# A scatter of expert rows that waits for its predecessor only where both may hold the same token

## The chip, the cores and the metric

The kernel runs on one core of a Trainium2 chip. The metric is device time in microseconds (us), the median of three timed runs.

## The reference

A gated cross-attention is followed by a mixture of experts, in fp32; 4 sequences of 512 tokens, 512 features. Cut to what matters:

```python
x = x + tanh(g_xattn[0]) * attention(layernorm(x), ctx)     # softmax over 512 keys, projections of 128
h = layernorm(x).reshape(2048, 512)
w = sigmoid(h @ Wg.T);  top2 of (w + bias);  weights normalised over the two
g = silu(h @ W1[e]) * (h @ W3[e]) * weight[e]               # 8 experts, 256 wide
out = g @ W2[e]                                             # summed over a token's two experts
x = x + tanh(g_ffn[0]) * out
```

With the reference's inputs the top two send 368, 1214, 1280 and 1234 tokens to experts 0, 1, 2 and 5, and none to the other four.

## The kernel before, in words

The attention goes batch by batch (four batches) and leaves x in `out` and the normalised rows in `xn_dram`, in HBM. Then come the experts, in 39 blocks of 128 rows, each of one expert. 39 is what the worst routing could need, so the last blocks can be empty; the rows that a block lacks point to pad rows behind the 2048 tokens. The blocks are listed on the chip in three parts, each as soon as enough batches are routed: part 0 has blocks 0 to 7, part 1 blocks 8 to 15, part 2 blocks 16 to 38. Within a part they stand by expert. With the reference's inputs the experts of the blocks are

```
part 0:  0 1 1 1 1 2 2 2
part 1:  0 1 1 1 2 2 2 2
part 2:  0 1 1 1 2 2 2 5 5 5 5 5 5 5 5 5 5, then six empty blocks
```

A block goes through five engines:

- GpSimd (POOL) copies the block's token numbers (L1062) and issues an indirect DMA that gathers its rows from `xn_dram` into one of four buffers (L1065). `gather(j + 4)` waits for `g_ready` of block j.
- TensorE (PE) transposes the rows (L1221), multiplies by W1 and W3 (`hidden`, L1317), transposes the gated result (`turn_g`, L1327) and multiplies by W2 (`project_out`; from block 13 on L1342 to L1347, with operands split in two). It runs one block ahead with `hidden`. Blocks 14 to 37 are in a loop of four blocks.
- ScalarE (ACT) applies silu (L920), copies the transposed rows (L849) and copies the output from PSUM into one of two buffers `y_sb` (`evacuate_y`, L926), after the scatter two blocks before has landed.
- VectorE (DVE) gates (L669), splits operands (L586, L676 to L681), and makes the lists of the blocks (`take_blocks`, L578 and L579). It reads a block's expert number into a register with `value_load` (L662), as PE does (L1225).
- POOL copies the token numbers for the scatter (L1070) and issues an indirect DMA that adds the 128 rows to `out` (L1076).

A token stands in two blocks, of different experts, and a scatter with an add reads the row and writes it. So in the kernel before each scatter waits until all before it have landed: one semaphore `y_added`, 16 a scatter. On POOL the order is written out: `both(j)` is `gather(j + 4)`, then `scatter(j)`. The last four scatters have no gather beside them.

Of the kernel before, what the change touches and what calls it, by code (L numbers as in the profile page):

```python
# [26 lines left out]
I32 = mybir.dt.int32  # L27
ALU = mybir.AluOpType
# [3 lines left out]
P = 128  # L32
# [12 lines left out]
BLOCKS = (TOPK * TOKENS + E * (P - 1)) // P  # L45
# [17 lines left out]
def gated_xattn_moe(nc, x_rows, x_cols, ctx_cols, wqk, bqk, wg, w13, w2, router_bias, gates, xn_dram, out):  # L63
    ctx = ExitStack()
    with ctx:
        def sb(name, shape, dt=F32):
            return ctx.enter_context(nc.sbuf_tensor(name, shape, dt))

        def sem(name):
            return ctx.enter_context(nc.semaphore(name))  # L70
# [15 lines left out]
        ones = sb("ones", [P, P], F32R)  # L86
        token_id = sb("token_id", [P, NB * T])
        pad_row = sb("pad_row", [P, 1])
        col_e = sb("col_e", [P, 1])
        col_e_i = sb("col_e_i", [P, 1], I32)  # L90
        col_lb = sb("col_lb", [P, 1])
        col_lb_i = sb("col_lb_i", [P, 1], I32)
# [4 lines left out]
        def parts(tensor, *sizes):  # L97

            ends = [sum(sizes[:i + 1]) for i in range(len(sizes))]
            return [tensor[:, end - size:end] for size, end in zip(sizes, ends)]  # L100
# [16 lines left out]
        y_sb, gl, glT, _ = parts(plain_ops, 2 * N, 2 * F, 2 * P, 2 * P)  # L117
        y_sb = y_sb.rearrange("p (u n) -> p u n", u=2)
# [25 lines left out]
        turned = sb("turned", [P, 4 * KN * P])  # L144
        xnT, xgT = (v.rearrange("p (u k m) -> p u k m", u=2, k=KN) for v in parts(turned, 2 * KN * P, 2 * KN * P))
        _, wqk_sb, zero_rows = parts(turned, 2 * KN * P, KC * 2 * D, N)
        wqk_sb = wqk_sb.rearrange("p (k d) -> p k d", k=KC)

# [36 lines left out]
        sel = sb("sel", [P, BLOCKS])  # L185
# [2 lines left out]
        silu_warm = sb("silu_warm", [P, 1])  # L188
        scatter_tok = sb("scatter_tok", [P, 2], I32)
        blk_e = sb("blk_e", [1, BLOCKS], I32)  # L190

        xg = probs_xg[:].rearrange("p (g c) -> p g c", g=GATHERS)

# [32 lines left out]
        ps_blk = ps_r[0:1, 384:384 + BLOCKS]  # L226
# [11 lines left out]
        const_pool, const_ready, zeros_ready, gate_ready = sem("const_pool"), sem("const_ready"), sem("zeros_ready"), sem("gate_ready")  # L238
# [17 lines left out]
        sel_ready, slots_done, slots_ready = sem("sel_ready"), sem("slots_done"), sem("slots_ready")  # L256

        xg_loaded = [sem(f"xg_loaded{i}") for i in range(GATHERS)]
        y_added = sem("y_added")
        gather_tok_ready, scatter_tok_ready = sem("gather_tok_ready"), sem("scatter_tok_ready")  # L260
        w13_hi_ready, w13_raw_read, w13_lo_ready = sem("w13_hi_ready"), sem("w13_raw_read"), sem("w13_lo_ready")
        w2_hi_ready, w2_raw_read, gT_hi_ready = sem("w2_hi_ready"), sem("w2_raw_read"), sem("gT_hi_ready")
# [19 lines left out]
        def batches(eng, step):  # L282

            step(0, True, False)
            with eng.Fori(1, NB - 1) as b:
                step(b, False, False)
            return step(NB - 1, False, True)
# [23 lines left out]
        def _(sp):  # L311
# [78 lines left out]
            sp.wait_ge(weights_stored, 16 * (NB - 2))  # L390
            sp.wait_ge(last_weights_stored, 16 * 2)
            sp.wait_ge(pads_stored, 48)
            sp.wait_ge(y_added, 16 * BLOCKS)


        @block.vector
        def _(dve):
            steps = [0]

            def then(ins):  # L400

                steps[0] += 1
                ins.then_inc(dve_step, 1)
                wait_step(steps[0])

            def wait_step(n):
                dve.wait_ge(dve_step, base[0] + n)
# [4 lines left out]

            base = [0]

            dve.wait_ge(const_pool, 5)
            then(nc.vector.tensor_scalar(col_e_i[:], col_p_i[:], 4, None, ALU.logical_shift_right))
            then(nc.vector.tensor_scalar(col_lb_i[:], col_p_i[:], LB - 1, None, ALU.bitwise_and))
            then(nc.vector.tensor_copy(col_e[:], col_e_i[:]))
            then(nc.vector.tensor_copy(col_lb[:], col_lb_i[:]))
            then(nc.vector.tensor_scalar(block_full[:], col_lb[:], float(P), float(P), ALU.mult, ALU.add))  # L420
            then(nc.vector.tensor_scalar(block_any[:], col_lb[:], float(P), 1.0, ALU.mult, ALU.add))
# [153 lines left out]
            def take_blocks(part):  # L575
                lo, hi, _ = PARTS[part]
                dve.wait_ge(slots_done, part + 1)
                nc.vector.tensor_scalar(slot_tok[:, lo:hi], ps_slot[:, lo:hi], pad_row[:, 0:1], None, ALU.add)  # L578
                nc.vector.tensor_copy(blk_e[:, lo:hi], ps_blk[:, lo:hi]).then_inc(slots_ready, 1)  # L579
                dve.wait_ge(slots_ready, part + 1)  # L580

            def turn_low(j, par):
# [183 lines left out]
        def _(act):  # L766
# [155 lines left out]
            def evacuate_y(j, par, first=False):  # L922
                act.wait_ge(y_done, j + 1)
                if not first:
                    act.wait_ge(y_added, 16 * (j - 1))
                nc.scalar.copy(y_sb[:, par, :], ps_a[par][:]).then_inc(y_ready, 1)  # L926

            def slot(s, u):
# [32 lines left out]
        def _(pool):  # L961
            def own_wait():

                pool.nop(nofuse=True)

            nc.gpsimd.iota(iota_f[:], [[1, P]], base=0, channel_multiplier=0,
                           allow_small_or_imprecise_dtypes=True).then_inc(const_pool, 1)
            nc.gpsimd.iota(token_id[:], [[P, NB * T]], base=-TOKENS, channel_multiplier=1,
                           allow_small_or_imprecise_dtypes=True).then_inc(const_pool, 1)
            nc.gpsimd.iota(pad_row[:], [[1, 1]], base=TOKENS, channel_multiplier=1,  # L970
                           allow_small_or_imprecise_dtypes=True).then_inc(const_pool, 1)
            nc.gpsimd.iota(col_p_i[:], [[1, 1]], base=0, channel_multiplier=1).then_inc(const_pool, 1)
            nc.gpsimd.memset(neg_half[:], -0.5).then_inc(const_pool, 1)
            nc.gpsimd.memset(zero_rows, 0.0).then_inc(zeros_ready, 1)
            pool.wait_ge(const_pool, 5)

            def normalise_probs(b, i):
                pool.wait_ge(rinv_ready, T * b + i + 1)
# [79 lines left out]
            def gather(j, buf, rows, first=False):  # L1058
                if not first:
                    pool.wait_ge(g_ready, j - GATHERS + 1)  # L1060
                    own_wait()
                nc.gpsimd.tensor_copy(gather_tok[:, buf:buf + 1], slot_tok[:, bass.ds(j, 1)]).then_inc(gather_tok_ready, 1)  # L1062
                pool.wait_ge(gather_tok_ready, j + 1)
                own_wait()
                nc.gpsimd.indirect_dma_start(xg[:, buf, :], None, xn_dram[0:rows, :],  # L1065
                                             bass.IndirectOffsetOnAxis(ap=gather_tok[:, buf:buf + 1], axis=0)
                                             ).then_inc(xg_loaded[buf], 16)

            def scatter(j, par, rows, first=False):
                nc.gpsimd.tensor_copy(scatter_tok[:, par:par + 1], slot_tok[:, bass.ds(j, 1)]).then_inc(scatter_tok_ready, 1)  # L1070
                pool.wait_ge(scatter_tok_ready, j + 1)
                pool.wait_ge(y_ready, j + 1)
                if not first:
                    pool.wait_ge(y_added, 16 * j)
                own_wait()
                nc.gpsimd.indirect_dma_start(out[0:rows, :], bass.IndirectOffsetOnAxis(ap=scatter_tok[:, par:par + 1], axis=0),  # L1076
                                             y_sb[:, par, :], None, compute_op=ALU.add).then_inc(y_added, 16)

            def rows_there(part):

                batches_in = PARTS[part][2]
                pool.wait_ge(slots_ready, part + 1)
                for h in range(2):
                    pool.wait_ge(xn_stored[h], 16 * batches_in)
                    pool.wait_ge(x2_stored[h], 16 * batches_in)
                pool.wait_ge(weights_stored, 16 * (NB - 2))
                if batches_in > NB - 2:
                    pool.wait_ge(last_weights_stored, 16 * (batches_in - (NB - 2)))
                if batches_in < NB:
                    return batches_in * L  # L1090
                pool.wait_ge(pads_stored, 48)
                return TOKENS + P

            def both(j, u, rows):
                gather(j + GATHERS, u % GATHERS, rows)
                scatter(j, u % 2, rows, isinstance(j, int) and j == 0)

            def run(lo, hi, rows):

                peeled = (hi - lo) % GATHERS if hi - lo >= 2 * GATHERS else hi - lo  # L1100
                for j in range(lo, lo + peeled):
                    both(j, j, rows)
                if lo + peeled < hi:
                    with pool.Fori(lo + peeled, hi - GATHERS + 1, GATHERS) as j:
                        for u in range(GATHERS):
                            both(j + u, lo + peeled + u, rows)
# [4 lines left out]
                normalise_probs(0, i)  # L1111
            batches(pool, step)
            rows = rows_there(0)
            both(0, 0, rows)
            run(1, PARTS[0][1] - GATHERS, rows)
            rows = rows_there(1)
            run(PARTS[0][1] - GATHERS, PARTS[1][1] - GATHERS, rows)
            rows = rows_there(2)
            run(PARTS[1][1] - GATHERS, BLOCKS - GATHERS, rows)
            for j in range(BLOCKS - GATHERS, BLOCKS):  # L1120
                scatter(j, j % 2, TOKENS + P)
# [3 lines left out]
        def _(pe):  # L1125
# [65 lines left out]
            def list_blocks(part):  # L1191

                lo, hi, _ = PARTS[part]
                pe.wait_ge(sel_ready, part + 1)
                nc.tensor.matmul(ps_slot[:, lo:hi], table[:], sel[:, lo:hi], start=True, stop=True)
                nc.tensor.matmul(ps_blk[:, lo:hi], col_e[:], sel[:, lo:hi], start=True, stop=True).then_inc(slots_done, 1)

            def attend(b, t, last=False):

# [246 lines left out]
```

## Time and profile before

| | us |
|---|---|
| timed runs | 375.32, 377.68, 380.17 |
| median | 377.68 |
| profiled execution, first to last instruction | 373.7 |

Busy shares of that span: PE 89%, POOL 53%, DVE 50%, ACT 40%. A timeline row has the start in us from the span's start, the duration in us, the engine, the line, the operation, what it writes and reads, and in brackets the idle time of the engine ahead of it with what ended that. A DMA issue of POOL shows the time that POOL spends on it, not the transfer.

### The profile page before, as it was taken

What the parts mean: (1) busy time and instruction counts of PE and PEld (TensorE: products, weight loads), DVE (VectorE), ACT (ScalarE), POOL (GpSimd) and SP (SyncE); (2) the same over time, 40 slices, a digit from 0 to 9 for tenths busy, and PEclk for the clock granted to TensorE, in tenths of its full rate; (3) what the DMA queues carried; (4) which work ended last, traced back from release to release, by engine and by line L of the source; (5) the groups of instructions that cost most, each with busy time, mean ns of one, the idle gap of its engine ahead of it and who ended that gap; (6) DMA issues with size and microseconds to landing.
All of it is one profiled execution on the core that took longest, in us unless ns stands there. A gap on an engine that the chain in (4) does not pass through costs nothing.

```text
span 373.7 us, 6150 instructions
## 1 busy us (share of the span) xinstructions
PE 330.9 (89%) x1566; PEld 237.0 (63%) x1567; DVE 188.5 (50%) x485; ACT 149.3 (40%) x266; POOL 198.6 (53%) x288
## 2 busy tenths in 40 slices
PE   4689999798999999999999989998999989999800
PEld 1255768575867745667767767776776767677500
DVE  2377647967695558754894283333333323333200
ACT  2665663554343445653824422322322232233100
POOL 1735851763543734866674665555554655555231
PEclk9999999897899689999999999999999999999975
DMA  6999378149707450554536445455456545554332
GB/s 208 386 407 430 120 231 332 57 119 357 311 0 265 135 169 23 122 85 89 93 78 116 84 89 90 87 107 93 88 102 106 91 89 110 95 95 93 56 56 28
DMA packets 21762, 53.16 MB, mean 142 GB/s; under 512 B 3728, under 2 KB 3760, under 8 KB 20848
## 3 DMA queue, kind: packets, MB, share of 16 engines
q0 software_dynamic: 8800, 20.64, 30.0%
q1 hardware_dynamic: 12944, 32.31, 23.6%
q8 instruction: 8, 0.13, 0.1%
q14 instruction: 10, 0.08, 0.1%
HBM read 33.74 MB, written 19.21 MB: 142 GB/s over the span
## 4 chain that ended last, share of the span: by engine, by line
DMA 40%; PE 23%; DVE 13%; issue 11%; POOL 5%; ACT 3%; POOLq 1%; SPq 1%; DVEq 1%; ACTq 0%
DMA out<-plain_ops,scatter_tok 34%; PE ps_e L1317 6%; PE ps_a L1213 4%; DMA rows_sb<-x_rows 3%; PE ps_e L1213 2%; DMA xT_sb<-x_cols 2%; PE ps_e L1131 2%; PE ps_e L1142 2%; PE ps_a L1337 2%; DVE hots L549 2%; DVE split_ops L445 1%; POOL scatter_tok L1070 1%; DMA probs_xg<-xn_dram,gather_tok 1%; PE ps_t L1221 1%; POOL probs_xg L1065 1%
## 5 line engine op out<-in xcount | busy, mean ns | idle before, releaser
L1076 POOL DMA_INDIRECT out<-plain_ops,scatter_tok x39 | 65.1, 1669 | 67.9 <-DMA out<-plain_ops,scatter_tok 45.2
L669 DVE SCALAR_TENSOR_TENSOR plain_ops<-plain_ops,probs_xg,ps_e 128x256 f32<-128x256 f32 x39 | 18.7, 480 | 83.0 <-ACT plain_ops L920 79.7
L1065 POOL DMA_INDIRECT probs_xg<-xn_dram,gather_tok x39 | 42.2, 1081 | 30.8 <-POOL gather_tok L1062 30.8
L926 ACT COPY plain_ops<-ps_a 128x512 f32<-128x512 f32 x39 | 22.9, 587 | 80.2 <-DMA out<-plain_ops,scatter_tok 65.6
L1317 PE MATMUL ps_e<-w,split_ops 128*128 x137 | 38.4, 396 | 0.0
L920 ACT ACTIVATE plain_ops<-ps_e 128x256 f32<-128x256 f32 x39 | 14.9, 383 | 56.3 <-PE ps_e L1317 56.3
L1317 PE MATMUL ps_e<-w_hi,split_ops 128*128 x78 | 36.9, 481 | 0.0
L1317 PE MATMUL ps_e<-split_ops 128*128 x136 | 35.2, 337 | 0.0
L1213 PE MATMUL ps_a<-split_ops 128*128 128x512 f32 x96 | 31.5, 469 | 2.7 <-ACT split_ops L791 2.4
L1062 POOL COPY gather_tok<-slot_tok 128x1 int32 (+1 forms) x39 | 31.5, 807 | 3.9 <-DVE blk_e L579 3.6
L1317 PEld LDWEIGHTS ps_e<-split_ops 128*128 128x128 f32 x136 | 25.6, 189 | 5.4 <-issue 1.2
L1342 PE MATMUL ps_a<-w,plain_ops 128*128 x52 | 26.8, 598 | 2.2 <-DVE before L681 2.2
L1317 PEld LDWEIGHTS ps_e<-w,split_ops 128*128 128x128 f32 x137 | 25.6, 188 | 4.7 <-issue 0.3
L988 POOL TENSOR_TENSOR split_ops<-xT_sb,split_ops 128x512 fp32r<-128x512 f32 x16 | 20.1, 1279 | 15.6 <-ACT split_ops L798 15.6
L1213 PEld LDWEIGHTS ps_a<-split_ops 128*128 128x128 f32 x96 | 20.0, 215 | 12.3 <-issue 4.6
L586 DVE TENSOR_TENSOR split_ops<-ps_t,split_ops 128x512 fp32r<-128x512 f32 (+3 forms) x39 | 24.3, 623 | 4.3 <-ACT split_ops L849 3.4
L1221 PE MATMUL ps_t<-ident,probs_xg 128*128 128x128 f32 x156 | 24.5, 280 | 1.8 <-DMA probs_xg<-xn_dram,gather_tok 1.4
L1221 PEld LDWEIGHTS ps_t<-ident,probs_xg 128*128 128x128 f32 x156 | 18.8, 142 | 9.9 <-DMA probs_xg<-xn_dram,gather_tok 6.2
L1337 PE MATMUL ps_a<-w,plain_ops 128*128 x52 | 24.5, 593 | 0.0
L1317 PE MATMUL ps_e<-rows_sb,split_ops 128*128 x60 | 23.8, 397 | 0.0
L1213 PE MATMUL ps_e<-split_ops 128*128 128x512 f32 x96 | 23.1, 393 | 0.4 <-DVE rows_sb L465 0.4
L849 ACT CAST split_ops<-ps_t 128x512 fp32r<-128x512 f32 (+3 forms) x39 | 20.8, 533 | 6.1 <-PE ps_t L1221 4.7
(169 smaller groups left out, 679.9 us busy)
## 6 DMA issues: line engine op xcount, KB each, us to landing
w<-w SPq DMA_DIRECT2D x5, 2048.0 KB, 12.7
rows_sb<-x_rows SPq DMA_DIRECT2D x8, 512.0 KB, 4.6
xT_sb<-x_cols SPq DMA_DIRECT2D x4, 1024.0 KB, 7.4
out<-rows_sb SPq DMA_DIRECT2D x8, 512.0 KB, 2.9
xn_dram<-rows_sb SPq DMA_DIRECT2D x8, 512.0 KB, 4.8
plain_ops<-ctx_cols SPq DMA_DIRECT2D x4, 512.0 KB, 6.8
w<-w SPq DMA_DIRECT2D x2, 1024.0 KB, 9.7
probs_xg<-xn_dram,gather_tok POOLq DMA_INDIRECT x39, 3.5
```

Source lines behind the costliest of these rows:

```text
L586: nc.vector.tensor_tensor(xgT_lo[:, par, 0:n, :], ps_t[par][:, 0:n, :], xgT_hi[:, par, 0:n, :], ALU.subtract).then_inc(xgT_lo_ready, 1)
L849: last = nc.scalar.copy(xgT_hi[:, par, 0:n, :], ps_t[par][:, 0:n, :])
L926: nc.scalar.copy(y_sb[:, par, :], ps_a[par][:]).then_inc(y_ready, 1)
L988: nc.gpsimd.tensor_tensor(xT_lo[:, :, rows], xT_sb[:, :, rows], xT_hi[:, :, rows], ALU.subtract).then_inc(xT_lo_ready, 1)
L1062: nc.gpsimd.tensor_copy(gather_tok[:, buf:buf + 1], slot_tok[:, bass.ds(j, 1)]).then_inc(gather_tok_ready, 1)
L1065: nc.gpsimd.indirect_dma_start(xg[:, buf, :], None, xn_dram[0:rows, :], bass.IndirectOffsetOnAxis(ap=gather_tok[:, buf:buf + 1], axis=0)). ...
L1076: nc.gpsimd.indirect_dma_start(out[0:rows, :], bass.IndirectOffsetOnAxis(ap=scatter_tok[:, par:par + 1], axis=0), y_sb[:, par, :], None, c ...
L1213: mm = nc.tensor.matmul((ps_av_last if last else ps_av)[t][:], x_part[:, k, t * P:(t + 1) * P], p_part[:, k, :], start=(n == 0 and k == 0) ...
L1221: tr = nc.tensor.transpose(ps_t[buf % 2][:, k, :], xg[:, buf, k * P:(k + 1) * P], ident[:])
L1317: mm = nc.tensor.matmul(ps_e[par][:, columns], rows[:, par, k, :], w[:, bass.ds(e * width, width)], start=(n == 0), stop=(n == len(passes) ...
L1337: mm = nc.tensor.matmul(ps_a[par][:], glT[:, k, :], w2_raw[k][:, bass.ds(e * N, N)], start=(k == 0), stop=(k == KF - 1))
L1342: nc.tensor.matmul(ps_a[par][:], glT[:, 1, :], w2_raw[1][:, bass.ds(e * N, N)], start=True, stop=False)
```

## The change

A scatter waits for two things instead of one: for the scatter two blocks before (which used the same buffers), and for a number of landings of the other parity that is read from a table made on the chip. Where the preceding block has the same expert and is not empty, that number leaves the preceding scatter out; elsewhere, and at a part's first block, it is all before. `y_added` becomes two semaphores, one for each parity. VectorE makes the table with the lists of the blocks: a block's code is its expert plus one, zero for an empty block. POOL reads the number with `value_load`. The scatters 0 to 2 have constants, and the scratch for POOL's DMA descriptors is halved to 8192 bytes a partition.

```diff
-        y_added = sem("y_added")
+        y_added = [sem(f"y_added{i}") for i in range(2)]
+        order_ready = sem("order_ready")
...
-            then(nc.vector.tensor_copy(col_e[:], col_e_i[:]))
+            then(nc.vector.tensor_scalar(col_code[:], col_e_i[:], 1.0, None, ALU.add))
...
-                nc.vector.tensor_copy(blk_e[:, lo:hi], ps_blk[:, lo:hi]).then_inc(slots_ready, 1)
+                then(nc.vector.tensor_copy(code[:, lo:hi], ps_blk[:, lo:hi]))
+                nc.vector.tensor_scalar(blk_e[:, lo:hi], code[:, lo:hi], 1.0, -1.0, ALU.max, ALU.add).then_inc(slots_ready, 1)
+
+                later, sooner = slice(lo + 1, hi), slice(lo, hi - 1)
+                then(nc.vector.tensor_tensor(same[:, later], code[:, later], code[:, sooner], ALU.is_equal))
+                then(nc.vector.scalar_tensor_tensor(same[:, later], code[:, later], 1.0, same[:, later], ALU.min, ALU.mult))
+                if lo > 0:
+                    nc.vector.tensor_copy(other_landed[:, lo:lo + 1], all_before[:, lo:lo + 1])
+                nc.vector.scalar_tensor_tensor(other_landed[:, later], same[:, later], -16.0, all_before[:, later],
+                                               ALU.mult, ALU.add).then_inc(order_ready, 1)
...
-                    act.wait_ge(y_added, 16 * (j - 1))
+                    act.wait_ge(y_added[par], 8 * (j - par))
...
+            nc.gpsimd.iota(all_before[:, 1:BLOCKS], [[16, BLOCKS // 2], [0, 2]], base=16, channel_multiplier=0,
+                           allow_small_or_imprecise_dtypes=True).then_inc(const_pool, 1)
...
-            def scatter(j, par, rows, first=False):
+            def scatter(j, par, rows):
+
+                few = isinstance(j, int) and j < 3
+                if not few or j == 2:
+                    pool.wait_ge(y_added[par], 8 * (j - par))
+                if not few:
+                    others = pool.value_load(other_landed[0:1, bass.ds(j, 1)], min_val=16, max_val=16 * BLOCKS)
                 nc.gpsimd.tensor_copy(scatter_tok[:, par:par + 1], slot_tok[:, bass.ds(j, 1)]).then_inc(scatter_tok_ready, 1)
                 pool.wait_ge(scatter_tok_ready, j + 1)
                 pool.wait_ge(y_ready, j + 1)
-                if not first:
-                    pool.wait_ge(y_added, 16 * j)
+                if not few:
+                    pool.wait_ge(y_added[1 - par], others)
+                elif j > 0:
+                    pool.wait_ge(y_added[1 - par], 16)
                 own_wait()
...
-                                             y_sb[:, par, :], None, compute_op=ALU.add).then_inc(y_added, 16)
+                                             y_sb[:, par, :], None, compute_op=ALU.add).then_inc(y_added[par], 16)
...
             rows = rows_there(0)
+            pool.wait_ge(order_ready, 1)
             both(0, 0, rows)
             run(1, PARTS[0][1] - GATHERS, rows)
             rows = rows_there(1)
+            pool.wait_ge(order_ready, 2)
...
-                nc.tensor.matmul(ps_blk[:, lo:hi], col_e[:], sel[:, lo:hi], start=True, stop=True).then_inc(slots_done, 1)
+                nc.tensor.matmul(ps_blk[:, lo:hi], col_code[:], sel[:, lo:hi], start=True, stop=True).then_inc(slots_done, 1)
...
-    nc = bacc.Bacc("TRN2", target_bir_lowering=False, num_devices=1)
+    nc = bacc.Bacc("TRN2", target_bir_lowering=False, num_devices=1, dynamic_dma_scratch_size=8192)
```

## Rows read from the trace of the kernel before

**Rows 1.** The page, chain that ended last: shares of the span by line.

```profile
DMA out<-plain_ops,scatter_tok 34%; PE ps_e L1317 6%; PE ps_a L1213 4%; DMA rows_sb<-x_rows 3%; PE ps_e L1213 2%; DMA xT_sb<-x_cols 2%; PE ps_e L1131 2%; PE ps_e L1142 2%; PE ps_a L1337 2%; DVE hots L549 2%; DVE split_ops L445 1%; POOL scatter_tok L1070 1%; DMA probs_xg<-xn_dram,gather_tok 1%; PE ps_t L1221 1%; POOL probs_xg L1065 1%
```

**Rows 2.** Timeline of POOL, one step from scatter 24 to scatter 25.

```profile
289.65 1.61 POOL L1076 DMA_INDIRECT out<-plain_ops,scatter_tok  x1 [1.50 <-DMA out<-plain_ops,scatter_tok]
...
292.24 1.02 POOL L1065 DMA_INDIRECT probs_xg<-xn_dram,gather_tok  x1 [0.78 <-POOL gather_tok L1062]
293.27 0.19 POOL L1070 COPY scatter_tok<-slot_tok 128x1 int32 x1
295.00 1.60 POOL L1076 DMA_INDIRECT out<-plain_ops,scatter_tok  x1 [1.55 <-DMA out<-plain_ops,scatter_tok]
```

**Rows 3.** Source view of the scatter's line L1076: issue to landing.

```profile
DMA to landing us min/median/max: 4.4/4.6/6.3
```

**Rows 4.** Timeline of POOL: scatters of blocks 13, 33 and 38.

```profile
228.97 1.60 POOL L1076 DMA_INDIRECT out<-plain_ops,scatter_tok  x1 [1.52 <-ACT plain_ops L926]
...
338.12 1.60 POOL L1076 DMA_INDIRECT out<-plain_ops,scatter_tok  x1 [1.36 <-DMA out<-plain_ops,scatter_tok]
...
365.33 1.57 POOL L1076 DMA_INDIRECT out<-plain_ops,scatter_tok  x1 [3.57 <-DMA out<-plain_ops,scatter_tok]
```

**Rows 5.** Timeline of PE: L1347 of blocks 13, 14, 16, 17, 20, 21, 33.

```profile
222.71 0.40 PE L1347 MATMUL ps_a<-w,ones 128*128 x1
...
227.74 0.40 PE L1347 MATMUL ps_a<-w,ones 128*128 x1
...
237.78 0.40 PE L1347 MATMUL ps_a<-w,ones 128*128 x1
...
243.09 0.40 PE L1347 MATMUL ps_a<-w,ones 128*128 x1
...
257.43 0.66 PE L1221 MATMUL ps_t<-ident,probs_xg 128*128 128x128 f32 x4 [0.50 <-DMA probs_xg<-xn_dram,gather_tok]
...
259.27 0.40 PE L1347 MATMUL ps_a<-w,ones 128*128 x1
...
265.40 0.40 PE L1347 MATMUL ps_a<-w,ones 128*128 x1
...
330.50 0.40 PE L1347 MATMUL ps_a<-w,ones 128*128 x1
```

**Rows 6.** Timeline of POOL: a scatter that found everything there.

```profile
193.46 0.22 POOL L1070 COPY scatter_tok<-slot_tok 128x1 int32 x1
194.58 1.60 POOL L1076 DMA_INDIRECT out<-plain_ops,scatter_tok  x1 [0.90 <-POOL scatter_tok L1070]
```

**Rows 7.** Chain in order of time: VectorE's load and the operation behind it.

```profile
137.68 0.31 DVEq L662
...
138.32 0.42 DVE plain_ops L676
```

**Rows 8.** Source view of L662, VectorE's loads: whole run, then 280 to 282.5 us.

```profile
L662 DVEq TENSOR_LOAD <-blk_e x39: 300/313/951, 130.8 to 345.9; - x39
...
L662 DVEq TENSOR_LOAD <-blk_e x1: 951/951/951, 281.3 to 281.3; - x1
```

**Rows 9.** Timeline of POOL: a late gather, a stretched copy, the first gather's copy.

```profile
281.49 1.01 POOL L1065 DMA_INDIRECT probs_xg<-xn_dram,gather_tok  x1 [0.80 <-POOL gather_tok L1062]
...
164.04 2.62 POOL L1062 COPY gather_tok<-slot_tok 128x1 int32<-128x1 int32 x1
...
120.66 0.18 POOL L1062 COPY gather_tok<-slot_tok 128x1 int32<-128x1 int32 x1 [3.65 <-DVE blk_e L579]
```

**Rows 10.** The page, costliest groups: ScalarE's copies of the output (busy, mean ns).

```profile
L926 ACT COPY plain_ops<-ps_a 128x512 f32<-128x512 f32 x39 | 22.9, 587 | 80.2 <-DMA out<-plain_ops,scatter_tok 65.6
```

**Rows 11.** Timeline of VectorE: around the lists of parts 0 and 2.

```profile
122.96 1.29 DVE L453 BATCH_NORM_STATS2 st<-rows_sb 128x6 f32<-128x512 f32 x2 [2.37 <-DMA rows_sb<-x_rows]
...
206.92 0.16 DVE L579 CAST blk_e<-ps_r 1x23 int32<-1x23 f32 x1
209.81 0.48 DVE L669 SCALAR_TENSOR_TENSOR plain_ops<-plain_ops,probs_xg,ps_e 128x256 f32<-128x256 f32 x1 [2.73 <-issue]
```

More of the change, by code:

```diff
@@ L88, in gated_xattn_moe @@
         pad_row = sb("pad_row", [P, 1])
-        col_e = sb("col_e", [P, 1])
+        col_code = sb("col_code", [P, 1])
         col_e_i = sb("col_e_i", [P, 1], I32)
@@ L190, in gated_xattn_moe @@
         blk_e = sb("blk_e", [1, BLOCKS], I32)
+        code = sb("code", [1, BLOCKS])
+        same = sb("same", [1, BLOCKS])
+        all_before = sb("all_before", [1, BLOCKS])
+        other_landed = sb("other_landed", [1, BLOCKS], I32)
         xg = probs_xg[:].rearrange("p (g c) -> p g c", g=GATHERS)
@@ L392, in _ @@
             sp.wait_ge(pads_stored, 48)
-            sp.wait_ge(y_added, 16 * BLOCKS)
+            for par in range(2):
+                sp.wait_ge(y_added[par], 16 * ((BLOCKS + 1 - par) // 2))
         @block.vector
@@ L413, in _ @@
             base = [0]
-            dve.wait_ge(const_pool, 5)
+            dve.wait_ge(const_pool, 6)
             then(nc.vector.tensor_scalar(col_e_i[:], col_p_i[:], 4, None, ALU.logical_shift_right))
             then(nc.vector.tensor_scalar(col_lb_i[:], col_p_i[:], LB - 1, None, ALU.bitwise_and))
-            then(nc.vector.tensor_copy(col_e[:], col_e_i[:]))
+            then(nc.vector.tensor_scalar(col_code[:], col_e_i[:], 1.0, None, ALU.add))
             then(nc.vector.tensor_copy(col_lb[:], col_lb_i[:]))
@@ L974, in _ @@
             nc.gpsimd.memset(zero_rows, 0.0).then_inc(zeros_ready, 1)
-            pool.wait_ge(const_pool, 5)
+            nc.gpsimd.iota(all_before[:, 1:BLOCKS], [[16, BLOCKS // 2], [0, 2]], base=16, channel_multiplier=0,
+                           allow_small_or_imprecise_dtypes=True).then_inc(const_pool, 1)
+            pool.wait_ge(const_pool, 6)
             def normalise_probs(b, i):
@@ L1095, in both @@
                 gather(j + GATHERS, u % GATHERS, rows)
-                scatter(j, u % 2, rows, isinstance(j, int) and j == 0)
+                scatter(j, u % 2, rows)
             def run(lo, hi, rows):
@@ L1116, in _ @@
             rows = rows_there(1)
+            pool.wait_ge(order_ready, 2)
             run(PARTS[0][1] - GATHERS, PARTS[1][1] - GATHERS, rows)
             rows = rows_there(2)
+            pool.wait_ge(order_ready, 3)
             run(PARTS[1][1] - GATHERS, BLOCKS - GATHERS, rows)
```

## The prediction

> **What bounds the kernel now.** I read the chain of work that ended last first: a third of the span is the landing of one kind of transfer, the scatter into `out` [rows 1]. Then GpSimd's (POOL's) timeline in the expert part, to see what stands between two scatters [rows 2]. From scatter to scatter 5.35 us pass (289.65 to 295.00); POOL's own work is over with the copy at 293.27, and the row at 295.00 names a scatter's landing as the end of its idle time. A scatter lands 4.6 us (median) after its issue [rows 3], and some 0.75 us more pass before the next starts. The chain from block 13 (228.97) to block 38 (365.33) has 25 steps of 5.45 us on average [rows 4]; the last five, 338.12 to 365.33, take 5.44 each.
>
> Third, TensorE's own pace, because it is nearly as slow. The last matmul of a block's output, L1347, comes for block 13 at 222.71 and for block 33 at 330.50 [rows 5], 5.39 us a block. Undisturbed it is 5.03 (222.71 to 227.74). Two things stretch it. It waits for late gathers (0.50 us ahead of L1221 at 257.43): gather(j+4) is queued on POOL between scatter(j-1) and scatter(j), so a late scatter makes a late gather. And at the back edge of its loop of four blocks it stands for 0.3 us where it was early (237.78 to 243.09 is 5.31) and 1.1 us where the gather was late (259.27 to 265.40 is 6.13). Block 33's last matmul ends at 330.9, its scatter starts at 338.12: the scatter chain is 7 us behind TensorE, and this lag holds TensorE back. So the chain sets the pace, with TensorE under 0.4 us a block behind it as the next bound.
>
> **What is removed.** From the reference's inputs I worked out the order of the blocks (given with the reference above). A block is freed where its predecessor in the same part has the same expert, from block 3 on: 3, 4, 6, 7, 10, 11, 13, 14, 15, 18, 19, 21, 22 and 24 to 32, 22 of 38. Blocks 1, 2, 5, 8, 9, 12, 16, 17, 20, 23 and 33 to 38 still wait for all before them; the last six are empty, so the tail is chained as before and is not shortened. It only starts earlier. The whole gain is therefore how much earlier scatter 33 starts than 338.12.
>
> A freed step costs what POOL needs itself: 2.59 from a scatter to the next gather (289.65 to 292.24), 1.03 to the scatter's copy [rows 2], and 1.12 from that copy to the scatter where nothing was waited for (193.46 to 194.58) [rows 6]. That is 4.74 us. A freed step is thus worth 0.7 us (5.44 less 4.74), not the whole landing, and at 4.74 us apart two scatters overlap hardly at all, so I expect no dearer landings.
>
> **What is added on POOL.** A wait for the scatter two before, and a load of one number into a register, both between the gather's issue and the scatter's copy; behind them stand that scatter and all later gathers. The wait costs nothing: two steps are at least 9.5 us, a landing 4.6. The load is in no POOL row. VectorE loads the same way: alone it takes 0.31, and with its register work 0.64 to the next operation (137.68 to 138.32) [rows 7]. Over the whole run the load's median is 313 ns, the longest 951 [rows 8]. That longest one began at 281.3 and ended 0.75 us after the start of a gather at 281.49 [rows 9]: a load that meets a gather's beginning is held until then. POOL's load will meet just that moment, right behind its own gather, but the gather holds POOL for 1.02 us anyway, so 0.75 plus 0.33 of register work (0.64 less 0.31) nearly fits under it. Bounds: 0 (all hidden) to 1.3 (the load waits for the gather's end, takes a long 0.95 and 0.35 of registers). I take 0.1, nearest to the row in which another engine's load meets a gather. The freed step becomes 4.85.
>
> The page "DMA: Bandwidth & Descriptors" of the Trainium skill ("Latency and other measured facts") puts a tensor_load at no less than some 600 ns. The short loads here, at 0.31, contradict it and the long ones pass it. If 0.6 stood bare in each step, a freed step would be 5.34 and most of the gain gone.
>
> **Scatter 33, worked out twice.** By POOL: from 13 to 33 there are 15 freed steps and five that wait (16, 17, 20, 23, 33): 15 x 4.85 + 5 x 5.44 = 100.0, so 228.97 + 100.0 = 329.0, less what block 13 has gained by then. Of the seven freed steps up to 13, several are stretched by other work (the gather's copy at 164.04 takes 2.62 [rows 9]), and block 13's output is ready only at 223.8, so the gain there is 0 to 4; I take 2. That gives 327.0. By TensorE, no longer held by gathers: 222.71 + 20 x 5.03 + 5 edges of 0.3 = 324.8, to 328.8 with edges of 1.1; the matmul's 0.4, ScalarE's copy of 0.59 [rows 10] and about 0.7 to the scatter bring 326.5 (to 330.5). The two bind about equally, each by turns, so I add 0.5 to the later: scatter 33 at 327.5, 10.6 us earlier. Bounds: 325.8 with edges of 0.15 and a full early gain, 332 with a load of 0.3 and no early gain.
>
> **The small parts.** VectorE makes the numbers. Ahead of `slots_ready` there is one operation more (the code's copy, about 0.2 with its own wait, by the neighbouring cast's 0.16 [rows 11]); POOL's first gather waits on just that (3.65 idle until L579 [rows 9]), so 0.2 us is on the path. The other three or four, 0.8 us in all, lie beside idle time: part 0's ahead of a load of rows that is waited for 2.37, part 2's ahead of 2.73 idle; part 1's ends under TensorE's matmuls of the next block. Uncovered, they would cost 0.8 each time. POOL's waits for `order_ready`, ScalarE's wait on the parity's semaphore (the same landing as before) and the one iota at the start are free. The scratch that is halved shows in no row. With at most four gathers and two scatters outstanding I take nothing; a smaller one makes no transfer shorter, so it can't gain, and if POOL ever stood for room, the nearest row is an issue of 1.6 us [rows 2], once or twice, 3 us, inside the range.
>
> The sum: 10.6 - 0.2 = 10.4 us. The profiled execution spans 373.7 us, so 363.3 after; the median of the timed runs, 377.68, is 4.0 above that span, and I keep that difference: **367.3 us**.
>
> **Rivals.** *The load eats the gain.* If it runs only after the gather is finished, with its short price of 0.64, a freed step is 5.38 and 22 steps give back about 1.3 us: 376.4. For it: POOL's row is the one that doesn't exist. Against: on the other engines loads and operations overlap.
>
> *POOL becomes slower than the chain was.* With 1.3 us bare in every step that has a gather, waiting or not, POOL's loop is 6.04 and passes the old 5.44; from block 3 to 34 that is 31 x 0.6 = 18.6 us, 396 us. It decides from a load of 0.7 us on (5.44 less 4.74). For it: a load of 0.95 beside a gather is in the trace; against: that longest one ended 0.75 after the gather's start, still inside its 1.02.
>
> *TensorE takes over fully.* If its edges stay at 1.1, scatter 33 comes at 330.5 and the gain is 7.4: 370.3. For it: the edge at 259.27 cost so much; against: it followed a late gather.
>
> *It frees less than it says*, if the numbers on the chip don't mark what I derived: between 368 and 377, say 374. The profile can't tell; the derivation from the inputs speaks against it.
>
> **How the numbers follow.** My forecast as worked out 0.59 (363.5 to 370), TensorE's edges 0.10, the load eating the gain 0.14, freeing less 0.05, POOL slower 0.12. About 2%, 7.6 us here, is what a measurement of this kernel can tell from no change. Faster by more (under 370.1): nearly all of the forecast and a small part of the edges' case, 0.59. Within 2%: the rest of these, the eaten gain and the lesser one, 0.29. Slower by more: 0.12. The range must leave out no more than 2 in 10: from 364.5 to 376.5 it takes in the forecast but its lowest end, the edges, the lesser one and most of the eaten gain, about 0.82. The likeliest case has 363.5 to 370 to itself.
>
> **What will show it.** In the trace after: scatters of blocks 24 to 32 about 5.0 to 5.1 us apart, no more held by a landing; scatters 33 to 38 still 5.44 apart; POOL's load 0.3 to 1.0 long, ended within 1.1 us of the gather's start; no wait for gathers ahead of L1221; L1347 of block 33 near 325. It is wrong if the scatter's copy starts more than 0.4 us later behind the gather than 1.03, or if scatters that are not chained come over 5.3 apart with TensorE waiting.

## The result and the profile after

The changed kernel takes 364.78 us (median of four runs, 362.63 to 366.22) beside 377.23 of the kernel before in the same call: ratio 0.964 (95% interval 0.959 to 0.969). Taken from the 377.68 of the forecast that is 364.0, a gain of 13.6 us where I forecast 10.4, and half a microsecond below the low end of my range. In two later calls the ratio was 0.949 (0.939 to 0.958) and 0.964 (0.956 to 0.972). Ratios and medians leave out executions that took over 1.5% longer than the fastest of their kernel in the same call.

The profiled execution spans 364.5 us. Its chain of work that ended last, by engine and by line, answers to [rows 1]:

```profile
PE 47%; DMA 20%; DVE 13%; issue 7%; POOL 5%; ACT 3%; POOLq 1%; SPq 1%; DVEq 1%; ACTq 0%
PE ps_e L1345 19%; DMA out<-plain_ops,scatter_tok 16%; PE ps_a L1241 4%; PE ps_e L1241 4%; PE ps_a L1370 4%; PE ps_t L1249 3%; PE ps_a L1373 2%; DMA rows_sb<-x_rows 2%; DVE hots L555 2%; DMA xT_sb<-x_cols 2%; PE ps_e L1159 2%; PE ps_e L1170 2%; PE ps_a L1365 2%; PE ps_e L1355 2%; POOL probs_xg L1082 1%
```

The landing of scatters fell from 34% to 16% of the span, and TensorE took its place (L1345 is `hidden`, L1317 before). These shares are not firm: in x4 below, the same kernel with a larger scratch and the same pace, the page gives the landings 35%. A freed scatter starts close to a landing that it does not wait for, and the page can still name that landing as what released it. The timeline of POOL after, with the scatters of blocks 0, 13, 24, 25, 32, 33 and 38 (L1101) and one whole freed step, from 24 to 25, answers to [rows 2, 4]:

```profile
152.38 1.64 POOL L1101 DMA_INDIRECT out<-plain_ops,scatter_tok  x1 [0.89 <-ACT plain_ops L941]
...
230.56 1.60 POOL L1101 DMA_INDIRECT out<-plain_ops,scatter_tok  x1 [0.84 <-DMA out<-plain_ops,scatter_tok]
...
286.66 1.61 POOL L1101 DMA_INDIRECT out<-plain_ops,scatter_tok  x1 [0.84 <-DMA out<-plain_ops,scatter_tok]
287.69 0.78 POOL L1079 COPY gather_tok<-slot_tok 128x1 int32 x1
289.26 1.01 POOL L1082 DMA_INDIRECT probs_xg<-xn_dram,gather_tok  x1 [0.80 <-POOL gather_tok L1079]
290.36 0.18 POOL L1093 COPY scatter_tok<-slot_tok 128x1 int32 x1
291.38 1.60 POOL L1101 DMA_INDIRECT out<-plain_ops,scatter_tok  x1 [0.84 <-DMA out<-plain_ops,scatter_tok]
...
325.26 1.61 POOL L1101 DMA_INDIRECT out<-plain_ops,scatter_tok  x1 [0.84 <-DMA out<-plain_ops,scatter_tok]
...
331.05 1.60 POOL L1101 DMA_INDIRECT out<-plain_ops,scatter_tok  x1 [1.88 <-DMA out<-plain_ops,scatter_tok]
...
358.59 1.57 POOL L1101 DMA_INDIRECT out<-plain_ops,scatter_tok  x1 [3.69 <-DMA out<-plain_ops,scatter_tok]
```

A freed step is 4.72 us (286.66 to 291.38) where [rows 2] have 5.35. The row at 291.38 still names a landing, but its 0.84 us of idle time are the copy's own wait, as where nothing was waited for in [rows 6]. The landing itself shows it, in the source view of L1101 for scatter 24 alone:

```profile
DMA to landing us min/median/max: 4.9/4.9/4.9
```

Scatter 25 starts 4.72 us after scatter 24, so 0.2 us before that one has landed. By the landings in the trace, 20 of the 22 freed scatters start at most 0.6 us after the preceding landing, ten of them before it; those that wait start 0.84 us or more after it. Blocks 3 and 7 are stretched by other work to 8.3 and 7.5 us, as they were before (8.3 and 7.0), and tell nothing. The step to block 33 waits for a landing again (1.88 idle, 5.79 long), and from there to block 38 the chain takes 27.5 us, as before. For the stretch ahead of block 0 the row of the kernel before is

```profile
148.93 1.64 POOL L1076 DMA_INDIRECT out<-plain_ops,scatter_tok  x1 [0.89 <-ACT plain_ops L926]
```

Cut at these rows, the two profiled executions compare so:

| stretch | before, us | after, us | difference |
|---|---|---|---|
| start to scatter 0 | 148.9 | 152.4 | +3.5 |
| scatter 0 to 33 | 189.2 | 178.7 | -10.5 |
| scatter 33 to 38 | 27.2 | 27.5 | +0.3 |
| scatter 38 to the end | 8.3 | 6.0 | -2.4 |

The second line is what the forecast was about. The first and the last had no term of that size in it. TensorE's timeline after (L1375 was L1347; blocks 13, 14, 16, 17, 20, 21 and 33) answers to [rows 5]:

```profile
226.15 0.40 PE L1375 MATMUL ps_a<-w,ones 128*128 x1
...
231.17 0.39 PE L1375 MATMUL ps_a<-w,ones 128*128 x1
...
241.22 0.39 PE L1375 MATMUL ps_a<-w,ones 128*128 x1
...
246.25 0.40 PE L1375 MATMUL ps_a<-w,ones 128*128 x1
...
261.32 0.39 PE L1375 MATMUL ps_a<-w,ones 128*128 x1
...
266.35 0.40 PE L1375 MATMUL ps_a<-w,ones 128*128 x1
...
326.65 0.40 PE L1375 MATMUL ps_a<-w,ones 128*128 x1
```

Every block takes 5.02 or 5.03 us, 20 blocks 100.5, and the back edges of the loop (241.22 to 246.25, 261.32 to 266.35) cost nothing any more.

POOL's load, which no row of before had, in the source view of its line (duration min/median/max in ns, first and last start): all 36, then the one of the step above.

```profile
L1092 POOLq TENSOR_LOAD <-other_landed x36: 284/784/938, 170.7 to 352.9; - x36
...
L1092 POOLq TENSOR_LOAD <-other_landed x1: 841/841/841, 289.1 to 289.1; - x1
```

It starts just ahead of the gather at 289.26 and ends at 289.97, 0.7 us into it, as the rows of the other engines said [rows 8, 9]; the scatter's copy starts 1.10 us behind the gather, where it was 1.03.

### The profile page after: what moved, and what is told of

The parts are those of the page before. It is cut to its first block, busy times and chain, and to the rows that moved or that the text cites. A ratio compares the mean times of both kernels' runs of the same rounds, so it can differ in the third digit from the quotient of the medians.

```text
span 364.5 us, 6294 instructions
## 1 busy us (share of the span) xinstructions
PE 328.2 (90%) x1566; PEld 238.2 (65%) x1567; DVE 192.5 (53%) x499; ACT 149.0 (41%) x266; POOL 199.4 (55%) x290
## 4 chain that ended last, share of the span: by engine, by line
PE 47%; DMA 20%; DVE 13%; issue 7%; POOL 5%; ACT 3%; POOLq 1%; SPq 1%; DVEq 1%; ACTq 0%
PE ps_e L1345 19%; DMA out<-plain_ops,scatter_tok 16%; PE ps_a L1241 4%; PE ps_e L1241 4%; PE ps_a L1370 4%; PE ps_t L1249 3%; PE ps_a L1373 2%; DMA rows_sb<-x_rows 2%; DVE hots L555 2%; DMA xT_sb<-x_cols 2%; PE ps_e L1159 2%; PE ps_e L1170 2%; PE ps_a L1365 2%; PE ps_e L1355 2%; POOL probs_xg L1082 1%
## 5 line engine op out<-in xcount | busy, mean ns | idle before, releaser
L1101 POOL DMA_INDIRECT out<-plain_ops,scatter_tok x39 | 63.8, 1635 | 53.2 <-DMA out<-plain_ops,scatter_tok 33.7
L1082 POOL DMA_INDIRECT probs_xg<-xn_dram,gather_tok x39 | 43.4, 1112 | 32.7 <-POOL gather_tok L1079 28.8
L1345 PE MATMUL ps_e<-w,split_ops 128*128 x137 | 38.3, 395 | 0.0
L1345 PE MATMUL ps_e<-w_hi,split_ops 128*128 x78 | 37.0, 483 | 0.0
L1345 PE MATMUL ps_e<-split_ops 128*128 x136 | 35.3, 338 | 0.0
L1345 PEld LDWEIGHTS ps_e<-split_ops 128*128 128x128 f32 x136 | 25.7, 189 | 5.5 <-issue 1.2
L1345 PEld LDWEIGHTS ps_e<-w,split_ops 128*128 128x128 f32 x137 | 25.7, 189 | 4.9 <-issue 0.3
L1241 PE MATMUL ps_e<-split_ops 128*128 128x512 f32 x96 | 24.6, 410 | 0.0
L1345 PE MATMUL ps_e<-rows_sb,split_ops 128*128 x60 | 23.8, 397 | 0.0
L1249 PE MATMUL ps_t<-ident,probs_xg 128*128 128x128 f32 x156 | 23.4, 272 | 0.0
L1159 PE MATMUL ps_e<-plain_ops,turned 128*128 128x512 f32 x32 | 17.9, 701 | 5.2 <-DMA plain_ops<-ctx_cols 5.2
```

The source lines that it names most:

```text
L1159: mm = nc.tensor.matmul(ps_qk[proj][:], wqk_sb[:, k, proj * D:(proj + 1) * D], ctx_sb[:, k, :], start=(k == 0), stop=(k == KC - 1))
L1241: mm = nc.tensor.matmul((ps_av_last if last else ps_av)[t][:], x_part[:, k, t * P:(t + 1) * P], p_part[:, k, :], start=(n == 0 and k == 0) ...
L1249: tr = nc.tensor.transpose(ps_t[buf % 2][:, k, :], xg[:, buf, k * P:(k + 1) * P], ident[:])
L1345: mm = nc.tensor.matmul(ps_e[par][:, columns], rows[:, par, k, :], w[:, bass.ds(e * width, width)], start=(n == 0), stop=(n == len(passes) ...
```

## The experiments

Two things were to be told apart: whether the mechanism was as forecast (the load covered by the gather, the gain from the freed steps alone), and where the missing 2 to 3 us came from. Theory A: the end of the kernel, by the halved scratch. Theory B: the executions differ from each other, and the profile that I read was a fast one.

**1. The kernel before, profiled again; the scratch alone; the additions without their effect; the change with a larger scratch.**

x1_before_again is the kernel before. 

> The kernel before, unchanged, for a second profile beside the first. Both theories of the missing 2 us need its spread. Theory A (the halved scratch shortens the end of the kernel): the stretch from the last scatter's landing to the end of the span is 3.7 us again, and the ratio is 1.000 within 0.006. Theory B (the end varies from execution to execution): that stretch is anything from 1.2 to 3.7 us. The first scatter's start tells how much of the 3.45 us that it came later in the changed kernel is spread: within 1 us of 148.9 if the change makes it late, 149 to 153 if it is spread.

x2_before_8k:

```diff
-    nc = bacc.Bacc("TRN2", target_bir_lowering=False, num_devices=1)
+    nc = bacc.Bacc("TRN2", target_bir_lowering=False, num_devices=1, dynamic_dma_scratch_size=8192)
```

> The kernel before with the scratch for POOL's descriptors halved and nothing else. Theory A: the drain at the end shrinks by 2.4 us (landing of the last scatter to end about 1.3 instead of 3.7), all else as before, ratio 0.993 to 0.994. Theory B, and my prediction's term of nothing for the scratch: ratio 1.000 within 0.005, end as in the kernel before.

x3_after_allwait, on the changed kernel; it leaves no computation out:

```diff
-                nc.vector.scalar_tensor_tensor(other_landed[:, later], same[:, later], -16.0, all_before[:, later],
+                nc.vector.scalar_tensor_tensor(other_landed[:, later], same[:, later], 0.0, all_before[:, later],
```

> The changed kernel with all its additions (load, table, two semaphores, small scratch), but the number in the table never leaves a landing out, so every scatter waits for all before it. If the gain comes from the 22 freed steps: steps of 5.4 to 5.5 us throughout, block 33's scatter 185 to 190 us behind block 0's as in the kernel before (189.2), and a ratio of 0.99 to 1.00 (with theory A 0.993). If instead something else of the change brings the gain (the semaphores of each parity, the small scratch), it keeps most of it: ratio under 0.98. If the load costs, it is slower than before by 0.1 to 0.6 us a step: 1.01 to 1.06.

x4_after_scratch15872, on the changed kernel:

```diff
-dynamic_dma_scratch_size=8192)
+dynamic_dma_scratch_size=15872)
```

> The changed kernel with a scratch of 15872 bytes instead of 8192 (the old 16384 doesn't fit beside the new tiles). Theory A: the end is 2.2 to 2.4 us longer than in the changed kernel, ratio about 0.970 instead of 0.964. Theory B: the same time as the changed kernel, 0.964 within 0.005. The steps between scatters are the same under both.

Measured, in this order: ratios of 0.999 (0.994 to 1.004), 1.001 (0.996 to 1.006), 1.006 (1.001 to 1.011) and 0.964 (0.956 to 0.972). Both ratios on the scratch are those of theory B: x2 leaves out the 0.993 to 0.994 of theory A, while the interval of x4 takes in its 0.970. The end of the span, in the source view of the drain that POOL makes when its program is over (ns; the drain starts 0.2 us ahead of the last scatter and ends after its landing), for the kernel before, for the changed kernel and for x4:

```profile
L65 POOLq DRAIN  x1: 8327/8327/8327, 365.1 to 365.1; - x1
```

```profile
L65 POOLq DRAIN  x1: 5942/5942/5942, 358.4 to 358.4; - x1
```

```profile
L65 POOLq DRAIN  x1: 8299/8299/8299, 359.9 to 359.9; - x1
```

With 16384 bytes the drain is 8.33 us, with 8192 5.94, and the changed kernel with 15872 has 8.30: the 2.4 us at the end are the scratch's. In all profiles the drain is 8.33 us with 16384 bytes, 8.0 and 8.3 with 15872 and 5.8 to 6.2 with 8192, so theory A holds for the end of the trace. That the time of the kernel before falls with it is not shown (x2).

With all waits kept the gain is gone (x3), so the rest of it hangs on the freed waits. x3 was slower than I had expected: a ratio of 0.99 to 1.00, and block 33's scatter 185 to 190 us behind block 0's, where it is 196.5. By the landings in the traces, most scatters of x3 start 0.89 us after the landing that they wait for, and most of the kernel before 0.80; over 33 steps that is 3 us. Two scatters of x3, blocks 24 and 25, are 5.73 us apart (ScalarE's copy, which the rows name, is that of the block behind, and itself starts on the landing that the scatter waits for):

```profile
293.75 1.61 POOL L1101 DMA_INDIRECT out<-plain_ops,scatter_tok  x1 [1.55 <-ACT plain_ops L941]
...
299.48 1.60 POOL L1101 DMA_INDIRECT out<-plain_ops,scatter_tok  x1 [1.82 <-ACT plain_ops L941]
```

And theory B holds as well: in x1, blocks 0 and 33 of the same kernel are 193.1 us apart, not 189.2.

```profile
151.30 1.64 POOL L1076 DMA_INDIRECT out<-plain_ops,scatter_tok  x1 [0.89 <-ACT plain_ops L926]
...
344.41 1.60 POOL L1076 DMA_INDIRECT out<-plain_ops,scatter_tok  x1 [1.99 <-DMA out<-plain_ops,scatter_tok]
```

**2. The load uncovered, and the tail freed.**

x5_after_again is the changed kernel. 

> The changed kernel unchanged, for a second profile and times beside the next three. If a freed step is POOL's own work with the load hidden: freed steps 4.7 to 4.8, L1370 every 5.02 us without back edges, block 33's scatter 178 to 179 us behind block 0's as in the first profile (178.7), ratio 0.960 to 0.969. The first scatter starts between 149 and 154 if its place is spread and not the change.

x6_after_bareload, on the changed kernel:

```diff
-                if not few:
-                    others = pool.value_load(other_landed[0:1, bass.ds(j, 1)], min_val=16, max_val=16 * BLOCKS)
                 nc.gpsimd.tensor_copy(scatter_tok[:, par:par + 1], slot_tok[:, bass.ds(j, 1)]).then_inc(scatter_tok_ready, 1)
                 pool.wait_ge(scatter_tok_ready, j + 1)
                 pool.wait_ge(y_ready, j + 1)
+                if not few:
+                    others = pool.value_load(other_landed[0:1, bass.ds(j, 1)], min_val=16, max_val=16 * BLOCKS)
```

> The changed kernel with POOL's load moved from under the gather to behind the waits for the scatter's copy and for the output, where nothing covers it. If the load costs nothing only because the gather covers it: the copy-to-scatter part of a freed step grows by 0.5 to 0.7 us, freed steps 5.2 to 5.5, the lag behind TensorE doesn't shrink, block 33's scatter 184 to 189 us behind block 0's, and the ratio goes to 0.975 to 0.99. Rival (the register load is free wherever it stands, since POOL's engine works on meanwhile): steps under 4.9, same ratio as the changed kernel.

x7_free_empty, on the changed kernel (`xn_dram` and `out` get 256 pad rows, all zeroed at the start, and `pad_shift` holds 0 or 128 by the block's parity):

```diff
-                nc.vector.tensor_scalar(slot_tok[:, lo:hi], ps_slot[:, lo:hi], pad_row[:, 0:1], None, ALU.add)
+                if part < len(PARTS) - 1:
+                    nc.vector.tensor_scalar(slot_tok[:, lo:hi], ps_slot[:, lo:hi], pad_row[:, 0:1], None, ALU.add)
+                else:
+                    then(nc.vector.scalar_tensor_tensor(odd_pad[:, lo:hi], ps_slot[:, lo:hi], 0.0, pad_shift[:, lo:hi],
+                                                        ALU.is_equal, ALU.mult))
+                    nc.vector.scalar_tensor_tensor(slot_tok[:, lo:hi], ps_slot[:, lo:hi], pad_row[:, 0:1], odd_pad[:, lo:hi],
+                                                   ALU.add, ALU.add)
...
-                then(nc.vector.scalar_tensor_tensor(same[:, later], code[:, later], 1.0, same[:, later], ALU.min, ALU.mult))
+                then(nc.vector.scalar_tensor_tensor(same[:, later], code[:, later], 0.0, same[:, later], ALU.is_equal, ALU.max))
```

> The changed kernel with pad rows of its own for each parity of blocks (two sets of 128 behind the tokens), so that an empty block shares no row with the block before it, and with the empty blocks freed in the table as well. 28 of 38 steps are free, the last six among them. If the tail is held by the scatter chain alone: scatters 33 to 38 follow TensorE's outputs (5.0, 4.6, 2.9 us), the stretch from scatter 33 to 38 is 20 to 23 us instead of 27.5, the end comes 7 to 8 us earlier, ratio 0.943 to 0.949. Rival (POOL or the landings, now overlapping, hold the tail): the stretch stays over 25 us and the ratio over 0.957.

x8_free_empty_4k is x7 with `dynamic_dma_scratch_size=4096`. 

> The same with a scratch of 4096 bytes. If the drain at the end goes with the scratch's size (3.8 us at 16384, 3.6 at 15872, 1.5 at 8192), it falls to 0.2 to 0.5 us from the last landing to the end, 1.1 us less than with 8192, ratio 0.940 to 0.946. Rival (a small scratch makes POOL stand for room): gathers or scatters that take over 1.1 or 1.7 us on POOL where VectorE isn't busy, steps over 5.02, and the ratio above that with 8192.

Measured: x5 0.949 (0.939 to 0.958), x6 0.976 (0.962 to 0.989), x7 0.931 (0.923 to 0.940), x8 0.933 (0.924 to 0.942). The kernel before was slower in this call (median 384.50 us), while the changed one took 364.54, beside 364.78 in the first; so the ratios of x5, x7 and x8 lie below those expected. The cover was real. In x6 the load is short (source view, then the timeline of the step to block 25), but it stands bare between the copy and the scatter:

```profile
L1095 POOLq TENSOR_LOAD <-other_landed x36: 285/292/508, 174.5 to 366.6; - x36
```

```profile
294.30 1.61 POOL L1101 DMA_INDIRECT out<-plain_ops,scatter_tok  x1 [1.46 <-DMA out<-plain_ops,scatter_tok]
...
296.91 1.01 POOL L1082 DMA_INDIRECT probs_xg<-xn_dram,gather_tok  x1 [0.80 <-POOL gather_tok L1079]
297.93 0.19 POOL L1091 COPY scatter_tok<-slot_tok 128x1 int32 x1
299.58 1.60 POOL L1101 DMA_INDIRECT out<-plain_ops,scatter_tok  x1 [1.46 <-DMA out<-plain_ops,scatter_tok]
```

The freed step is 5.28 us (294.30 to 299.58), copy to scatter 1.65 instead of 1.02, and from block 0 to 33 it takes 190.0 us, 1 us over what I had expected. My first rival was this kernel, only that the change doesn't put the load there. As the duration of a load, the floor of some 600 ns for a tensor_load (the Trainium skill, "DMA: Bandwidth & Descriptors", "Latency and other measured facts") disagrees with these traces: 292 ns is the median in x6, where the load stands alone, and 784 in the changed kernel, where most meet a gather. What a bare load adds to a step here, with its register work, is 0.56 us (5.28 less 4.72).

In x7 scatter 33 follows scatter 32 by 4.7 us. The scatters of blocks 33 to 38 and TensorE's last output:

```profile
329.99 1.60 POOL L1112 DMA_INDIRECT out<-plain_ops,scatter_tok  x1 [0.84 <-DMA out<-plain_ops,scatter_tok]
...
335.07 1.61 POOL L1112 DMA_INDIRECT out<-plain_ops,scatter_tok  x1 [0.84 <-DMA out<-plain_ops,scatter_tok]
...
338.57 1.60 POOL L1112 DMA_INDIRECT out<-plain_ops,scatter_tok  x1 [1.70 <-ACT plain_ops L950]
...
343.55 1.58 POOL L1112 DMA_INDIRECT out<-plain_ops,scatter_tok  x1 [3.18 <-DMA out<-plain_ops,scatter_tok]
...
348.40 1.57 POOL L1112 DMA_INDIRECT out<-plain_ops,scatter_tok  x1 [3.06 <-DMA out<-plain_ops,scatter_tok]
...
351.32 1.57 POOL L1112 DMA_INDIRECT out<-plain_ops,scatter_tok  x1 [1.15 <-ACT plain_ops L950]
```

```profile
349.55 0.40 PE L1386 MATMUL ps_a<-w,ones 128*128 x1
```

The tail takes 21.3 us instead of 27.5, and the last scatter starts 1.8 us after TensorE's last matmul began: now TensorE bounds the expert part to its end. At 358.05 us x7 is 6.5 us faster than the changed kernel in the same call, where I had expected 7 to 8. The smaller scratch of x8 shortens the drain once more, by 0.7 us against x7's 6.2, less than I had expected, and the time is the same within its interval (357.98 us):

```profile
L65 POOLq DRAIN  x1: 5552/5552/5552, 350.4 to 350.4; - x1
```

**3. The scratch in time, and the spread of the kernel before.**

x9_after_r5 is the changed kernel. 

> The changed kernel, as the base of the next one on the same chip. 362 to 367 us whatever the kernel before takes here, because its pace no longer goes with the landings; block 33's scatter 178 to 179 us behind block 0's.

x10_after_15872_r5 is x4 again. 

> The same with a scratch of 15872 bytes. If the scratch sets the drain at the end: 2.1 us from the drain alone, so a median 1.5 to 2.7 us above that of the changed kernel in the same call. If the drain is a spread or is given back elsewhere: within 0.8 us of it.

x11_before_8k_r5 is x2 again. 

> The kernel before with the scratch of 8192 bytes, again. If the drain is all that the scratch does: last landing to end 1.5 us, ratio 0.991 to 0.997. If the small scratch makes the chained steps dearer and takes the gain back: ratio 0.998 to 1.004, steps between scatters over those of the kernel before.

x12_before_p3 and x14_before_p4 are the kernel before, x13_before_8k_p3 and x15_before_8k_p4 are x2, each profiled once, in turn on one chip.

> The kernel before, one more profile. If the scratch of 16384 bytes goes with cheaper chained steps: block 33's scatter 188 to 194 us behind block 0's again (189.2 and 193.1 so far). If these were two lucky executions: anywhere from 188 to 198.

> The kernel before with 8192 bytes, one more profile on the same chip. If the small scratch makes the chained steps dearer: 195 to 198 us again from block 0's to block 33's scatter (196.3 and 196.8 so far). If not: 188 to 198, within the spread of the kernel before. End 1.5 us after the last landing under both.

> As x12: 188 to 194 us if the scratch of 16384 goes with cheaper steps, up to 198 if the first two profiles were lucky; end 3.8 us after the last landing.

> As x13: 195 to 198 us if the small scratch makes chained steps dearer, else within the spread of the kernel before.

Measured: medians of 365.23 (x9), 367.18 (x10) and 379.42 (x11) beside 379.68 of the kernel before; ratios 0.964 (0.956 to 0.972), 0.965 (0.957 to 0.974) and 0.997 (0.992 to 1.003). The larger scratch costs the changed kernel 1.95 us between medians, close to its drain, but the intervals overlap and the means are 0.8 us apart, so this call does not settle it. Over all calls the changed kernel averages 365.0 us in 14 runs, and with 15872 bytes 367.0 in 10. The single runs of the last call, x12 to x15, took 380.83, 377.62, 379.15 and 380.95. From all profiles, in us:

| kernel | scatter 0 starts | scatter 0 to 33 |
|---|---|---|
| before (first, x1, x12, x14) | 148.9, 151.3, 152.2, 150.3 | 189.2, 193.1, 191.3, 191.7 |
| before with 8192 (x2, x11, x13, x15) | 152.1, 150.3, 150.2, 151.3 | 196.3, 196.8, 192.9, 194.9 |
| changed (first, x5, x9) | 152.4, 150.5, 149.6 | 178.7, 178.5, 180.0 |
| changed with 15872 (x4, x10) | 153.7, 146.4 | 178.2, 181.5 |

The start of scatter 0 is spread over several microseconds in every kernel, so the 3.5 us at the start of the first pair lie within that spread, and nothing shows them to be the change's. The profile that I read was the shortest of four. One of the others, x14:

```profile
150.29 1.64 POOL L1076 DMA_INDIRECT out<-plain_ops,scatter_tok  x1 [0.89 <-ACT plain_ops L926]
...
342.04 1.60 POOL L1076 DMA_INDIRECT out<-plain_ops,scatter_tok  x1 [1.82 <-DMA out<-plain_ops,scatter_tok]
```

What stays open: in the profiles of the kernel before the small scratch goes with a longer chain, 195.2 us on average against 191.3. If that is its doing it gives the 2.4 us of the drain back. For it speaks the ratio of x2, whose interval (0.996 to 1.006) leaves out the 0.994 that the drain alone would give; the interval of x11 (0.992 to 1.003) takes it in. But 2.6 of the 3.9 us lie ahead of block 13: in three of the four profiles with 8192 bytes the steps to blocks 6 and 7 take 14.4 to 14.7 us together, in the fourth and in the kernel before 12.2 to 12.6. The two longest chains, x2 and x11, are also from executions (383.93 and 381.76 us) that the ratios leave out. The eight profiles overlap (x13 has 192.9, x1 193.1), so I call it neither shown nor excluded.

## Why the prediction was wrong, step by step

**The mechanism held.** The chain bounded the kernel, and steps were freed where the block order said (20 of the 22 can be seen). A freed step was put at 4.85 us; 17 of the 22 take 4.67 to 4.91, and the 15 between blocks 13 and 33 average 4.84. The load's 0.1 is 0.07 by the copy's delay. Up to block 13 I took a gain of 2 us and it is 1.9 (80.0 to 78.2 us from block 0). Scatter 33 was to start at 327.5 with scatter 0 at 148.9, 178.6 us behind it: 178.7 is measured. That it fits so closely is partly luck: the 0.5 us that I added for TensorE, which did not bind, stands where the five waiting steps took 27.8 us instead of 27.2, and two freed steps of 5.4 us (blocks 18 and 26) used up what the others saved. The tail is chained as before. The operation ahead of `slots_ready` costs 0.2: the code's copy and the cast behind it start 0.18 us apart in VectorE's timeline after, and the table's three operations end ahead of a wait for rows, as the cover wanted [rows 11]:

```profile
123.95 0.14 DVE L585 COPY code<-ps_r 1x8 f32<-1x8 f32 x1
124.13 0.16 DVE L586 TENSOR_SCALAR blk_e<-code 1x8 int32<-1x8 f32 x1
...
124.59 0.15 DVE L593 SCALAR_TENSOR_TENSOR other_landed<-same,all_before 1x7 int32<-1x7 f32 x1
125.92 1.29 DVE L459 BATCH_NORM_STATS2 st<-rows_sb 128x6 f32<-128x512 f32 x2 [1.18 <-DMA rows_sb<-x_rows]
```

**The step that failed first: "The scratch that is halved shows in no row", "I take nothing", "so it can't gain".** It gains 2.4 us at the end of the changed kernel: the drain after the last scatter goes from 8.3 to 5.9 us, and is back at 8.3 and 8.0 with 15872 bytes (x4, x10). In time the same 2.4 us show only roughly, as the 2.0 us between the averages of all calls. I had looked for the scratch where transfers are issued. The trace of before did show the drain as its last piece, and I had read the last scatter's landing as the end, although the span went on for 8.3 us from that scatter's start where a landing takes 4.6 [rows 3].

**The step that failed second: "377.68, is 4.0 above that span, and I keep that difference".** In all later runs a profiled execution's own time is 1.6 to 1.8 us above its span (366.22 and 364.5 for the changed kernel). So 373.7 belongs to an execution of about 375.3, the fastest of the three that I had, and the other 2.3 us are no overhead that stays. A good part of them belongs to the chain that the change shortens: it takes 189.2 us from scatter 0 to 33 in that execution and 191.3 to 193.1 in three others. Those three spans are 3.8 to 6.8 us longer, of which the chain has 2.1 to 3.9; most of the rest is a later start of scatter 0, which is not the change's. The same reading gave the price of a waiting step, 5.44 to 5.45; in the other profiles the mean step from block 13 to 33 is 5.55 to 5.63, so a freed step is worth 0.8 to 0.9 us, not 0.7. With the mean of four profiles the chain gives 191.3 - 179.1 = 12.2 us, and with the drain's 2.4 the gain would be 14.6, beside the 13.6 (11.7 to 15.6) measured.

**Smaller misses.** TensorE's back edges were put at 0.3 us and cost nothing, so the third rival is out. The two bounds were not equal: TensorE's output of block 33 was ready to be scattered about 328.3 (326.65, 0.4, 0.59 and 0.7), and the scatter came at 331.05, held by POOL's steps and by the landing of scatter 32. So the scatters of blocks 24 to 32 come 4.7 to 4.8 us apart (but for one step of 5.36, to block 26, with 0.6 us more idle time on POOL ahead of the gather, which no row explains) and still catch up with TensorE, where I wrote 5.0 to 5.1. The second rival, POOL slower than the chain, needed a load over 0.7 us in the open; even bare it costs 0.5 to 0.6 (x6).

## What to carry to other kernels

Before the price of a wait is read from one profile, compare that execution's own time with the other timed runs: what it lacks to the median may lie in the very chain that is to go. Look at what the span does after the last transfer has landed, and cost every edit, a buffer's size too, against that stretch as well. A landing that a row names as releaser is no proof of a wait; the time from that landing to the start is. A register load was cheap here behind an instruction that holds its engine anyway; moved 1 us later in the same loop it took back about half of the gain (ratios of 0.949 and 0.976 in the same call).

## What had not been expected of the hardware

- The drain at the end of POOL's program goes with the size of its descriptor scratch: 8.3 us at 16384 bytes, 8.0 and 8.3 at 15872, 5.8 to 6.2 at 8192, 5.6 at 4096. The landing of the last scatter, 4.3 to 4.8 us, lies within it.
- The chain of landings differs from execution to execution: 189.2 to 193.1 us from scatter 0 to 33 in four profiles of the kernel before, 178.5 to 180.0 in three of the changed one. That waiting for fewer landings makes a kernel steadier is not shown by so few.
- Two scatters in flight hardly overlap here: steps of 4.7 us stand against landings of 4.7 (median after). What a freed step gains is about the 0.8 us between a landing and the start of the scatter that waited for it.
